# Another hand-written order of work for an audio tower's attention and mixture-of-experts layers on one core

## Chip, cores and metric

One core of a Trainium2 chip. The metric is the device time of one execution in microseconds (us). The program uses TensorE (PE: matmuls and transposes), VectorE (DVE), ScalarE (ACT), GpSimd (POOL) and SyncE (SP, which only issues DMAs).

## The reference

The input x is 8 batches of 375 tokens with 128 features; the output has 373 tokens a batch, all in fp32.

```python
# 1. token block, for each batch
h = silu(conv1x1(x, 128->64)); h = silu(conv3(h, 64->64)); h = conv1x1(h, 64->128)
y = layer_norm(h + x)
y = layer_norm(gelu(y @ wf1.T + b) @ wf2.T + b + y)
h = max over 3 neighbouring tokens of y                      # 373 tokens
# 2. attention, one head of 128, for each batch
n = normalise(h); q = (n @ Wq + bq) / sqrt(128); k = n @ Wk + bk
h = h + softmax(q @ k.T) @ n
# 3. mixture of 8 experts, the best 2 of a token are used
n = normalise(h); gate = softmax(relu(n @ gw1 + gb1) @ gw2 + gb2); w = softmax(top2(gate))
h = h + sum over e of w[:, e] * (gelu(n @ we1[e] + be1[e]) @ we2[e] + be2[e])
```

## The kernel before

All work is cut into small named pieces, such as `sc1.4` (piece `sc1` of batch 4). Each engine walks through a list that is written out by hand: `PE_ORDER`, `DVE_ORDER`, `ACT_ORDER`, `POOL_ORDER`, `SP_ORDER` (lines 55 to 117). An engine does its pieces strictly in the order of its list, and a piece waits by semaphores for what it reads. In `PE_ORDER` each piece also names, behind the colon, the PSUM bank (0 to 7) that it writes. `claim` in the TensorE program makes it wait until the last reader of that bank is done. A vector piece that can run on either engine (`l1` to `l4`, `a4`, `a7`, `b1`, `bq`, `bk`, `h1`, `pt0` to `pt2`) runs on the engine in whose list it stands. So the five lists are the whole schedule: the order, the banks and the choice between VectorE and ScalarE.

The pieces, in the order in which a batch (a1, a2, a5, g1: a pair of batches) goes through them:

- **Token block.** `a1`, `a2` (convolutions, L962, L970; the silu is made of ScalarE's th and z and a product on DVE), `a3` (L986) with the statistics of the first norm on DVE, `p1` (POOL: the inverse root of the variance, a power, L444 and L446), `l1` (the norm applied, L662 on DVE or L509 on ACT), `a4` (transpose back), `a5`, `a6` (feed-forward, L999, L1006), `p2`, `l2`, `a7`, `mp` (maximum of three, DVE), `hr` (transposes, L1018, and statistics).
- **Attention.** `p3`, `l3`, `b1` (transposes, L949), `bq`, `bk` (L1027, L1031), `sc0` to `sc2` (scores, L1037; the row maximum on DVE, the exponential on ACT, L588), `pt0` to `pt2` (transposes of the probabilities, L1044), `at` (L1055), and on DVE the division, the sum and the statistics of the fourth norm.
- **Gate.** `p4`, `l4`, `h1` (transposes, L949), `g1`, `g2` (L1070, L1076; exponential on ACT), `g3` (the best two, on DVE; a tanh on ACT), for each pair of batches.
- **Experts, sparse half.** Batches 0, 1, 4, 5 are routed. `rk` (L1084, L1085) and DVE find each token's row in a table in DRAM; `rk.0` is pair 0 (batches 0, 1) and `rk.2` pair 2 (batches 4, 5). `scat.0` to `scat.23` (POOL, L469) write the tokens there, six indirect DMAs for each batch, 12 a pair. `cnt.0` works out 19 blocks of 256 rows and their experts. Then for each block n: `lx.n` (SP, L376) loads the rows, `lw.n` (POOL, L479) the weights, `T.n` (L1126), `xT.n` (ACT), `L1.n` (L1134), `gl.n` (ACT gelu, L633), `L2.n` (L1143), `yv.n` (DVE, L917), `st.n` (SP, L381). There are 6 slots of rows and weights, and two tiles each of `xT` and `gl` results. After the last `st`, `gat.0` to `gat.23` (POOL, L491, six a batch) fetch each token's two results, `fin.0` to `fin.3` (DVE, L927 and L931) weigh and add them, `out.0` to `out.3` (SP) store. `lx.0` waits for all 24 scatters and `gat.0` for all 19 stores.
- **Experts, dense half.** For batches 2, 3, 6, 7 all 8 experts are computed: `D1.n` (64 pieces, L1110, two for each expert of each batch), `dg.n` (ACT gelu, L621), `D2.n` (32 pieces, L1117, 12 matmul instructions each), `da.n` (DVE, L871, adds one expert's weighted result), `bd` (bias), `ct` (transposed weights), `od.0` to `od.3` (store). `D2.0` to `D2.7` are batch 2, `D2.24` to `D2.31` batch 7. Three tiles hold `dg` results, so `dg` of one expert waits for `D2` three experts back.

The wait lines that matter most here:

```python
if name == "lx": ... if b == 0: wait(sp, "tab", g + 1); for m in GROUPS[g]: sp.wait_ge(s_sc[m], 16 * NI)
if name == "gat": ... for i in range(YBUF): pool.wait_ge(s_ys[i], 16 * len(range(i, last, YBUF)))
if name == "fin": dve.wait_ge(s_ga[n], 16 * NI)
```

## Time and profile before

| what | us |
|---|---|
| three executions | 274.89, 277.18, 277.21 (median 277.18) |
| the profiled execution | 274.89, of which the span of its instructions is 272.4 |
| PE busy / DVE / ACT / POOL | 243.0 / 167.7 / 151.2 / 127.5 |
| mean granted clock of TensorE | 0.975 of full speed |

The times of all rows are counted from the first instruction of the span. 2.5 us of the profiled execution lie outside the span. "PEld" is TensorE's weight loading, which overlaps its matmuls. Since the lists are strict, the n-th group of instructions of an engine in the trace is the n-th piece of its list, and each piece can be given its time.

### The profile page before, as it was taken

Reading aid. Unit: us, or ns where it says so; the run is one execution under the profiler, and the core shown is the slowest. Engines: PE = TensorE matmul, PEld = TensorE weight load, DVE = VectorE, ACT = ScalarE, POOL = GpSimd, SP = SyncE. Lnnn points to the kernel's source line nnn. Section 1 sums busy time; section 2 is a strip of 40 time slices with the busy share of each in tenths; the row PEclk is TensorE's granted clock in tenths of the full one; section 3 lists DMA queues with packets and bytes.
Section 4 is the critical chain, followed back from the end, with each engine's and each line's share of the span. In section 5 each row is a group of like instructions: output and inputs, shape, how many; then the busy total and the mean of one; then the engine's idle time right before and its main releaser. Section 6 shows DMA issues by size and latency. Waiting matters only on the chain.

```text
span 272.4 us, 5149 instructions
## 1 busy us (share of the span) xinstructions
PE 243.0 (89%) x1484; PEld 186.9 (69%) x1484; DVE 167.7 (62%) x676; ACT 151.2 (56%) x305; POOL 127.5 (47%) x211
## 2 busy tenths in 40 slices
PE   2495998997799998799999979999999999999992
PEld 0243767687458855588778649888888887887781
DVE  1059899999867998647788656522622143554562
ACT  2133978876666597423684649575855524345430
POOL 8738576525402537663035885031122027887800
PEclk9999999999799999959999999999999999999997
DMA  5759999000000001110000218466666212223211
GB/s 122 194 161 256 286 407 408 35 1 0 2 0 0 4 0 45 43 30 2 0 2 20 75 45 287 153 210 228 227 206 234 84 42 58 64 68 83 68 43 45
DMA packets 22318, 28.87 MB, mean 106 GB/s; under 512 B 5791, under 2 KB 18532, under 8 KB 22292
## 3 DMA queue, kind: packets, MB, share of 16 engines
q1 hardware_dynamic: 16132, 19.02, 21.9%
q0 software_dynamic: 5584, 9.44, 11.4%
q8 instruction: 12, 0.20, 0.3%
q10 hardware_dynamic: 576, 0.10, 0.2%
q14 instruction: 14, 0.11, 0.1%
HBM read 10.28 MB, written 11.98 MB: 82 GB/s over the span
## 4 chain that ended last, share of the span: by engine, by line
PE 60%; DVE 13%; POOL 9%; issue 7%; DMA 6%; ACT 2%; another core or an unknown queue 1%; ACTq 1%; DVEq 0%; POOLq 0%
PE PS L1117 10%; PE PS L1110 8%; PE PS L1143 7%; POOL yg L491 6%; PE PS L1134 6%; PE PS L1037 5%; PE PS L1055 4%; DMA wm_p<-in_wm 3%; DVE stat L650 3%; PE PS L1044 3%; PE PS L949 2%; PE PS L970 2%; PE PS L1027 2%; DMA yg<-ys,pos_y 2%; PE PS L1031 2%
## 5 line engine op out<-in xcount | busy, mean ns | idle before, releaser
L621 ACT ACTIVATE gd<-PS,bias 128x373 f32<-128x373 f32 x64 | 35.8, 573 | 36.2 <-PE PS L1110 29.2
L1117 PEld LDWEIGHTS PS<-w_all,gd 128*125 128x125 f32 x384 | 46.3, 192 | 8.9 <-issue 5.0
L1117 PE MATMUL PS<-w_all,gd 128*125 128x128 f32 x384 | 49.0, 279 | 1.2 <-DVE x_sb L871 1.2
L1110 PE MATMUL PS<-xt_sb,w_all 128*128 128x373 f32 x128 | 46.6, 486 | 0.0
L491 POOL DMA_INDIRECT yg<-ys,pos_y x24 | 29.3, 1220 | 19.6 <-issue 19.6
L871 DVE SCALAR_TENSOR_TENSOR x_sb<-PS,comb,x_sb 125x128 f32<-125x128 f32 x84 | 24.3, 345 | 20.6 <-PE PS L1117 12.7
L444 POOL TENSOR_TENSOR ve<-mv,eps 125x3 f32<-125x3 f32 x32 | 6.8, 211 | 64.0 <-DVE mv L654 64.0
L469 POOL DMA_INDIRECT xs<-xn,pos_x x24 | 28.8, 1201 | 12.9 <-issue 6.9
L446 POOL TENSOR_TENSOR rstd<-ve,mhalf 125x3 f32<-125x3 f32 x32 | 28.0, 875 | 2.5
L1110 PEld LDWEIGHTS PS<-xt_sb,w_all 128*128 128x128 f32 x128 | 21.9, 192 | 9.2 <-issue 2.0
L917 DVE TENSOR_TENSOR yblk<-PS,blk_w 128x256 f32<-128x256 f32 x19 | 8.1, 425 | 27.5 <-PE PS L1143 27.5
L633 ACT ACTIVATE gb_t<-PS,blk_w 128x256 f32<-128x256 f32 x38 | 16.0, 474 | 14.4 <-PE PS L1134 14.4
L479 POOL DMA_DIRECT2D blk_w<-w_all x19 | 10.4, 553 | 25.2 <-issue 18.7
L1143 PE MATMUL PS<-blk_w,gb_t 128*128 128x128 f32 x152 | 20.5, 279 | 0.1
L1134 PE MATMUL PS<-xb_t,blk_w 128*128 128x256 f32 x76 | 19.7, 384 | 0.0
L1143 PEld LDWEIGHTS PS<-blk_w,gb_t 128*128 128x128 f32 x152 | 18.5, 191 | 1.7 <-ACT gb_t L633 1.0
L1055 PEld LDWEIGHTS PS<-xn,prob_t 125*125 125x125 f32 (+1 forms) x144 | 18.0, 197 | 1.4 <-issue 0.6
L1055 PE MATMUL PS<-xn,prob_t 125*125 125x129 f32 (+1 forms) x144 | 18.3, 282 | 0.0
L1037 PE MATMUL PS<-k_t,q_t 128*125 128x373 f32 x48 | 17.3, 490 | 0.1
L588 ACT ACTIVATE prob<-PS,nmax 125x373 f32<-125x373 f32 x24 | 12.4, 572 | 6.6 <-DVE nmax L772 6.3
L970 PE MATMUL PS<-hc,wm_p 128*128 128x375 f32 x24 | 10.4, 577 | 4.6 <-DMA wm_p<-in_wm 4.6
L1134 PEld LDWEIGHTS PS<-xb_t,blk_w 128*128 128x128 f32 x76 | 13.0, 190 | 1.6 <-ACT xb_t L626 0.2
(184 smaller groups left out, 440.6 us busy)
## 6 DMA issues: line engine op xcount, KB each, us to landing
xs<-gd SPq DMA_DIRECT2D x1, 6272.0 KB, 19.3
blk_w<-w_all POOLq DMA_DIRECT2D x19, 321.0 KB, 3.0
blk_x<-xs SPq DMA_DIRECT2D x19, 128.0 KB, 2.3
ys<-yblk SPq DMA_DIRECT2D x19, 128.0 KB, 2.0
xt_sb<-in_xt SPq DMA_DIRECT2D x8, 187.5 KB, 4.9
x_sb<-in_x SPq DMA_DIRECT2D x8, 187.5 KB
out<-ob SPq DMA_DIRECT2D x8, 186.0 KB
w_all<-in_we SPq DMA_DIRECT2D x1, 1024.0 KB
```

What stands on the lines that cost most here:

```text
L446: pool.tensor_tensor(rstd[i][:, n % 2, :], ve[i][:, n % 2, :], mhalf[:], ALU.pow)\
L469: pool.indirect_dma_start(xs[g], bass.IndirectOffsetOnAxis(ap=pos_x[:, b // 2, s, i:i + 1], axis=0), xn4[:, b % XN4, j, :], None).then_inc ...
L491: pool.indirect_dma_start(yg[:, m % 2, s, j, :], None, ys[g], bass.IndirectOffsetOnAxis(ap=pos_y[:, b // 2, s, i:i + 1], axis=0))\
L621: act.activation(gd[:, k % GD, c, 0:TP], of("D1", n)[:, 0:TP], ACT.Gelu, bias=bias128[:, 2 + k % E * HC + c:3 + k % E * HC + c]).then_inc( ...
L633: last = act.activation(gb_t[n % 2][:, c, :], of("L1", n)[:, c * BLK:(c + 1) * BLK], ACT.Gelu, bias=blk_w[i][:, 2 * H + c:2 * H + c + 1])
L871: last = dve.scalar_tensor_tensor(flat(dst)[j], flat(of("D2", n)[0:P, :])[j], w[:, j, b % 2, e:e + 1], flat(h2[:, b, :])[j], ALU.mult, ALU ...
L1037: pe.matmul(f[0:P, 0:TP], q_t[:, s, OFF[j]:OFF[j] + P], k_t[:, s, :], start=True, stop=True)\
L1055: last = pe.matmul(f[0:P, j * (D + 1):(j + 1) * (D + 1)], prob_t[0:ROWS[c], s, c, OFF[j]:OFF[j] + P], xn3[0:ROWS[c], s, c, :], start=(c == ...
L1110: pe.matmul(f[:, 0:TP], w_all[:, k % E, c * 128:(c + 1) * 128], x32[:, DENSE[k // E], 0:TP], start=True, stop=True).then_inc(S["D1"], 1)
L1117: last = pe.matmul(f[0:P, j * D:(j + 1) * D], gd[:, n % GD, c, OFF[j]:OFF[j] + P], w_all[:, n % E, H + c * D:H + (c + 1) * D], start=(c == ...
L1134: last = pe.matmul(f[:, c * BLK:(c + 1) * BLK], blk_w[i][:, c * 128:(c + 1) * 128], xb_t[n % 2][:], start=True, stop=True)
L1143: last = pe.matmul(f[:, t * D:(t + 1) * D], gb_t[n % 2][:, c, t * 128:(t + 1) * 128], blk_w[i][:, H + c * D:H + (c + 1) * D], start=(c == ...
```

## The change

The five lists are replaced by five others with the same pieces. Nothing else in the kernel changes: no tile, no wait rule and no instruction of a piece. Different are the order on each engine, the PSUM banks, and the engine of some pieces. Of the 32 norm applications `l1` to `l4`, 13 stand in `DVE_ORDER` before and 6 after; the other 7 go to ACT, and for each of them POOL's `p` piece has two more short instructions. On ACT's list the change between Exp (`sc`, `g2`) and Gelu (`a5`, `dg`, `gl`), each of which loads a function table, comes 15 times before and 13 times after. Batches 6 and 7 go through their token block later, `at.7`, `h1.7` and `g1.3` stand later among the sparse blocks (behind `L1.11` and `L1.13` instead of behind `T.0`, `T.5` and `T.6`), and more of the dense half stands ahead of `L2.18`.

The middle of the diff, and the ends of the lists:

```diff
--- before.py
+++ after.py
@@ -53,66 +53,66 @@
...
 PE_ORDER = """
...
-D2.2:6 h1.5:3 D1.10:0 a7.7:7 g1.2:3 D1.11:0 D2.3:7 g2.2:0 hr.6:3 hr.7:6 D1.12:7 D1.13:0 D2.4:6 D1.14:0 D1.15:7
-D2.5:6 b1.6:3 D1.16:2 D1.17:4 bq.6:3 bk.6:1 rk.2:0 cnt.0:5 D2.6:7 D1.18:4 D1.19:1 sc0.6:0 sc1.6:4 sc2.6:1 D2.7:2
-D1.20:3 D1.21:5 D2.8:7 D1.22:5 D1.23:2 D2.9:7 b1.7:2 D1.24:5 D1.25:3 bq.7:0 bk.7:4 pt0.6:1 pt1.6:0 pt2.6:2
-sc0.7:4 sc1.7:0 sc2.7:2 at.6:1 D2.10:3 D1.26:0 D1.27:2 pt0.7:1 pt1.7:4 pt2.7:5 D2.11:3 D1.28:5 D1.29:4 T.0:3
-at.7:5 T.1:3 L1.0:4 T.2:3 L1.1:2 T.3:0 L2.0:4 L1.2:2 T.4:4 h1.6:0 L2.1:3 L2.2:2 L1.3:3 T.5:2 h1.7:4 L1.4:0 T.6:2
...
-L1.18:3 L2.17:0 ct.3:1 L2.18:3 bd.2:1 bd.3:3 D2.13:0 D1.32:3 D1.33:1 D2.14:0 D1.34:1 D1.35:3 D2.15:0 D2.16:3
...
+D1.0:0 D1.1:6 b1.4:1 D1.2:2 bq.4:1 bk.4:3 D1.3:5 h1.3:4 D1.4:3 g1.1:4 g2.1:4 sc0.4:1 sc1.4:4 sc2.4:7 rk.0:0
+b1.5:6 a6.6:2 bq.5:6 bk.5:0 a6.7:3 sc0.5:0 sc1.5:1 sc2.5:4 pt0.4:7 pt1.4:6 pt2.4:5 D1.5:7 at.4:6 ct.0:0 ct.1:5
+pt0.5:4 pt1.5:1 pt2.5:0 bd.0:4 at.5:0 D2.0:4 D1.6:7 D1.7:5 h1.4:6 D2.1:0 D2.2:5 a7.6:2 D2.3:4 h1.5:2 D1.8:0
+a7.7:3 g1.2:2 D1.9:4 D1.10:3 g2.2:2 D1.11:0 hr.6:3 D2.4:4 D1.12:3 D1.13:0 D1.14:2 D1.15:5 D2.5:6 D2.6:0 D2.7:5
+rk.2:2 cnt.0:3 b1.6:7 D1.16:1 bq.6:7 bk.6:1 D1.17:2 D1.18:1 D1.19:2 D1.20:1 D1.21:2 sc0.6:7 sc1.6:2 sc2.6:4
+hr.7:1 bd.1:6 D2.8:3 D1.22:1 D1.23:7 D2.9:2 D2.10:4 D1.24:5 D1.25:7 D1.26:3 D1.27:5 D2.11:2 D1.28:4 D1.29:5
+b1.7:3 pt0.6:4 pt1.6:2 pt2.6:5 bq.7:4 at.6:5 T.0:4 bk.7:2 L1.0:4 T.1:3 D2.12:7 L2.0:3 L1.1:2 T.2:3 T.3:7 sc0.7:4
+sc1.7:5 L2.1:2 h1.6:7 L1.2:3 T.4:7 L1.3:2 L2.2:3 L1.4:7 L2.3:3 sc2.7:2 L2.4:3 T.5:7 T.6:1 D2.13:0 L1.5:1 T.7:2
+pt0.7:5 pt1.7:0 L1.6:3 pt2.7:0 D1.30:5 T.8:2 D1.31:0 D2.14:7 L2.5:3 L2.6:5 L1.7:3 T.9:5 L1.8:0 L2.7:3 T.10:5
+L1.9:7 L2.8:5 T.11:3 L2.9:7 L1.10:3 L1.11:7 at.7:5 L2.10:7 L2.11:3 T.12:0 T.13:2 D1.32:1 L1.12:5 L1.13:1 T.14:3
+L2.12:5 L2.13:1 h1.7:5 L1.14:3 g1.3:5 T.15:1 D1.33:7 L2.14:1 g2.3:5 L1.15:1 T.16:7 D1.34:5 D2.15:3 L2.15:5
+T.17:7 L1.16:1 D1.35:7 D1.36:3 T.18:2 D1.37:0 L1.17:4 L2.16:2 L1.18:7 L2.17:4 ct.2:3 L2.18:7 ct.3:0 bd.2:3
+D2.16:7 D2.17:3 D1.38:0 D1.39:7 D2.18:4 D1.40:7 D1.41:0 D2.19:3 D2.20:0 D1.42:7 D1.43:3 D1.44:4 D1.45:7 D2.21:3
...
 """
 DVE_ORDER = """
...
-mp.3 da.3 g2.2 hr.6 hr.7 da.4 g3.2 da.5 rk.2 cnt.0 da.6 da.7 sc0.6 sc1.6 da.8 sc2.6 l3.7 da.9 b1.7 bq.7 bk.7
-pt2.6 sc0.7 sc1.7 sc2.7 at.6 da.10 pt0.7 da.11 at.7 l4.6 yv.0 yv.1 yv.2 h1.7 yv.3 g2.3 yv.4 yv.5 yv.6 g3.3 cw.3
-da.12 yv.7 yv.8 yv.9 yv.10 yv.11 yv.12 yv.13 yv.14 yv.15 yv.16 yv.17 yv.18 bd.2 bd.3 da.13 da.14 da.15 da.16
...
+hr.4 at.3 g3.0 hr.5 bq.4 g2.1 sc0.4 l3.5 sc1.4 sc2.4 rk.0 bq.5 a6.6 g3.1 pt1.4 sc0.5 cw.1 sc1.5 sc2.5 at.4 a6.7
+bd.0 at.5 da.0 l2.6 da.1 a7.6 da.2 da.3 mp.3 g2.2 hr.6 g3.2 l3.6 rk.2 cnt.0 bq.6 da.4 da.5 sc0.6 sc1.6 hr.7
...
+yv.16 yv.17 yv.18 bd.2 da.16 da.17 da.18 da.19 da.20 fin.0 da.21 da.22 da.23 bd.3 fin.1 da.24 da.25 da.26 fin.2
...
 ACT_ORDER = """
...
-hr.4 l4.2 g2.0 h1.2 l2.6 hr.5 bq.4 g3.0 bk.4 l4.3 dg.0 dg.1 dg.2 g1.1 dg.3 dg.4 dg.5 sc0.4 b1.5 sc1.4 sc2.4 g2.1
...
+a5.3 dg.0 dg.1 dg.2 dg.3 b1.5 dg.4 g2.1 bk.5 sc0.4 sc1.4 sc2.4 g3.1 pt0.4 pt2.4 sc0.5 sc1.5 sc2.5 ct.0 pt0.5
+pt1.5 pt2.5 ct.1 dg.5 l4.4 dg.6 h1.4 dg.7 l4.5 l2.7 h1.5 a7.7 g1.2 dg.8 dg.9 dg.10 dg.11 hr.6 g2.2 dg.12 g3.2
...
+dg.26 dg.27 l3.7 dg.28 dg.29 b1.7 pt1.6 pt2.6 bq.7 xT.0 gl.0 xT.1 l4.6 gl.1 xT.2 xT.3 h1.6 gl.2 xT.4 gl.3 gl.4
+sc0.7 xT.5 xT.6 sc1.7 sc2.7 xT.7 pt0.7 pt1.7 gl.5 gl.6 xT.8 dg.30 dg.31 gl.7 xT.9 gl.8 xT.10 gl.9 xT.11 gl.10
...
 POOL_ORDER = """
...
-p2.5 p1.7 p4.0 p3.2 p4.1 p3.3 p4.2 p3.4 p2.6 p4.3 p3.5 scat.0 scat.1 scat.2 scat.3 scat.4 scat.5 scat.6 scat.7
-scat.8 p4.4 scat.9 scat.10 scat.11 p4.5 p2.7 p3.6 p3.7 scat.12 scat.13 scat.14 scat.15 scat.16 scat.17 scat.18
-scat.19 scat.20 scat.21 scat.22 scat.23 lw.0 lw.1 lw.2 lw.3 lw.4 p4.6 lw.5 p4.7 lw.6 lw.7 lw.8 lw.9 lw.10 lw.11
...
+p4.0 p3.2 p4.1 p3.3 p1.6 p1.7 p4.2 p3.4 p4.3 p3.5 scat.0 scat.1 scat.2 scat.3 scat.4 scat.5 scat.6 scat.7 scat.8
+scat.9 scat.10 p4.4 scat.11 p2.6 p4.5 p2.7 p3.6 scat.12 scat.13 scat.14 scat.15 scat.16 scat.17 scat.18 scat.19
+scat.20 scat.21 scat.22 scat.23 p3.7 lw.0 lw.1 lw.2 lw.3 lw.4 lw.5 p4.6 lw.6 lw.7 lw.8 lw.9 lw.10 lw.11 lw.12
+lw.13 lw.14 lw.15 p4.7 lw.16 lw.17 lw.18 gat.0 gat.1 gat.2 gat.3 gat.4 gat.5 gat.6 gat.7 gat.8 gat.9 gat.10
...
 SP_ORDER = """
...
-out.0 out.1 od.2 out.2 out.3 od.3
...
+st.5 st.6 lx.15 lx.16 st.7 lx.17 st.8 st.9 lx.18 st.10 st.11 st.12 st.13 st.14 od.1 st.15 st.16 st.17 st.18
+out.0 od.2 out.1 out.2 out.3 od.3
...
```


## Rows read from the trace of the kernel before

**Rows 1.** Windows: stretch; length, busy us (instructions) per engine; PEclk, DMA share, GB/s
```profile
38.00:62.80 24.80, 23.25 (x156) 18.04 (x153) 23.44 (x88) 20.02 (x45) 12.76 (x33) 1.00 0.42 169
62.80:98.40 35.60, 31.93 (x189) 23.20 (x189) 29.45 (x132) 23.18 (x47) 10.84 (x28) 0.95 0.00 1
98.40:123.40 25.00, 22.10 (x115) 16.84 (x116) 16.87 (x79) 13.95 (x27) 16.65 (x16) 0.86 0.14 33
123.40:143.10 19.70, 19.66 (x123) 14.88 (x121) 16.31 (x84) 12.37 (x23) 4.57 (x10) 1.00 0.00 1
143.10:171.60 28.50, 26.10 (x157) 20.13 (x158) 19.56 (x70) 17.80 (x30) 18.80 (x20) 1.00 0.37 116
171.60:219.10 47.50, 47.44 (x324) 41.24 (x323) 15.78 (x67) 28.99 (x72) 8.53 (x17) 1.00 0.55 184
219.10:257.60 38.50, 37.95 (x237) 29.65 (x237) 18.71 (x63) 15.99 (x28) 28.20 (x24) 1.00 0.26 66
```

**Rows 2.** Chain that ended last: start us, us, what
```profile
60.72 2.01 PE PS L1055 x18
...
82.13 2.00 PE PS L1055 x18
...
140.53 1.26 PE PS L1110 x4
...
263.01 3.96 PE PS L1117 x36
```

**Rows 3.** Groups by line: xcount | busy us, mean ns of one | idle before
```profile
L469 POOL DMA_INDIRECT xs<-xn,pos_x x24 | 28.8, 1201 | 12.9 <-issue 6.9 <-DVE pos_x L844 6.0
...
L446 POOL TENSOR_TENSOR rstd<-ve,mhalf 125x3 f32<-125x3 f32 x32 | 28.0, 875 | 2.5
...
L509 ACT ACTIVATE xn<-x_sb,nmr,rstd 125x128 f32<-125x128 f32 x15 | 6.3, 489 | 1.6 <-POOL nmr L453 1.4
...
L621 ACT ACT_TABLE_LOAD x5 | 6.4, 1283 | 3.7 <-PE PS L1117 3.6
```

**Rows 4.** Timeline 98 to 124 us: start us, us, engine, line [idle before]
```profile
98.41 0.39 PE L1084 MATMUL PS<-mask,before 125*125 125x48 f32 x2
...
100.67 1.32 POOL L469 DMA_INDIRECT xs<-xn,pos_x  x1 [0.23 <-issue]
...
115.65 0.19 POOL L444 TENSOR_TENSOR ve<-mv,eps 125x3 f32<-125x3 f32 x1 [1.71 <-DVE mv L654]
...
123.40 0.48 PE L949 MATMUL PS<-ident,xn 125*128 125x125 f32 x3
```

**Rows 5.** Timeline 143 to 172 us, PE, POOL and SP's queue
```profile
143.08 0.39 PE L1084 MATMUL PS<-mask,before 125*125 125x48 f32 x2
...
145.04 1.25 POOL L469 DMA_INDIRECT xs<-xn,pos_x  x1 [6.00 <-DVE pos_x L844]
...
161.54 1.19 POOL L469 DMA_INDIRECT xs<-xn,pos_x  x1 [0.30 <-issue]
...
166.29 7.07 SPq L376 DMA_DIRECT2D blk_x<-xs  x6
...
171.61 0.38 PE L1126 MATMUL PS<-ident,blk_x 128*128 128x128 f32 x2
```

**Rows 6.** Timeline 218 to 268 us, the end
```profile
218.00 1.13 PE L1143 MATMUL PS<-blk_w,gb_t 128*128 128x128 f32 x8
...
222.39 1.30 POOL L491 DMA_INDIRECT yg<-ys,pos_y  x1 [12.56 <-issue]
...
257.48 1.21 POOL L491 DMA_INDIRECT yg<-ys,pos_y  x1 [0.30 <-issue]
...
261.50 0.88 DVE L927 SCALAR_TENSOR_TENSOR acc<-yg,w_top,x_sb 125x128 f32<-125x128 f32 x3 [1.44 <-DMA yg<-ys,pos_y]
...
262.85 4.10 PE L1117 MATMUL PS<-w_all,gd 128*125 128x128 f32 x36
...
266.99 0.87 DVE L871 SCALAR_TENSOR_TENSOR ob<-PS,comb,x_sb 125x128 f32<-125x128 f32 x3 [0.45 <-PE PS L1117]
```

More of the change, by code:

```diff
@@ L76 @@
-D2.25:3 D1.56:5 D1.57:1 D2.26:0 D1.58:1 D1.59:5 D2.27:0 D1.60:5 D1.61:1 D2.28:0 D1.62:1 D1.63:5 D2.29:3 D2.30:5
-D2.31:3
+a1.0:0 a2.0:0 a3.0:0 a1.1:1 a3.1:2 a1.2:2 a2.1:0 bf.0:2 a4.0:1 a2.2:3 a4.1:0 a3.2:1 a1.3:2 a3.3:3 a5.0:0 a6.0:0
+a6.1:3 a4.2:2 a3.4:1 a3.5:4 a4.3:5 a7.0:0 a7.1:3 a5.1:5 a4.4:3 a6.2:5 hr.0:3 hr.1:0 a4.5:4 a6.3:1 a5.2:4 a2.3:0
+a7.2:5 a6.4:4 b1.0:3 b1.1:5 bq.0:3 bk.0:5 bq.1:2 bk.1:1 sc0.0:5 sc1.0:2 sc2.0:4 a7.3:1 a6.5:3 sc0.1:1 sc1.1:5
+sc2.1:2 pt0.0:4 pt1.0:0 pt2.0:6 a7.4:4 at.0:6 hr.2:5 a3.6:1 pt0.1:2 pt1.1:4 pt2.1:0 a7.5:3 a3.7:7 at.1:0 hr.3:3
@@ L78 @@
+D1.46:7 D1.47:4 D1.48:0 D2.22:7 D2.23:3 bd.3:0 D1.49:7 D1.50:4 D1.51:0 D1.52:7 D2.24:4 D2.25:7 D1.53:0 D1.54:4
+D1.55:3 D2.26:0 D1.56:3 D1.57:4 D1.58:7 D1.59:3 D2.27:4 D2.28:3 D2.29:7 D1.60:4 D1.61:3 D1.62:0 D1.63:4 D2.30:3
+D2.31:4
 """
 DVE_ORDER = """
[L80 to L82 removed]
@@ L88 @@
-da.17 fin.0 da.18 da.19 da.20 fin.1 da.21 da.22 da.23 da.24 fin.2 da.25 da.26 da.27 fin.3 da.28 da.29 da.30
-da.31
+a1.0 a2.0 a3.0 a3.1 a1.1 a1.2 bf.0 a4.0 a2.1 a3.2 a3.3 a2.2 a6.0 a6.1 a3.4 a3.5 a7.0 a7.1 mp.0 a1.3 a6.2 hr.0
+hr.1 l2.2 be1.0 a6.3 a7.2 a6.4 bq.0 bq.1 bk.1 sc0.0 sc1.0 sc2.0 a7.3 mp.1 sc0.1 sc1.1 sc2.1 a6.5 a2.3 at.0 pt2.1
+a7.5 hr.2 at.1 l4.0 hr.3 bq.2 mp.2 sc0.2 sc1.2 sc2.2 a3.6 a3.7 pt1.2 pt0.2 sc0.3 sc1.3 sc2.3 at.2 pt1.3 g2.0
+hr.4 at.3 g3.0 hr.5 bq.4 g2.1 sc0.4 l3.5 sc1.4 sc2.4 rk.0 bq.5 a6.6 g3.1 pt1.4 sc0.5 cw.1 sc1.5 sc2.5 at.4 a6.7
@@ L90 @@
+bd.0 at.5 da.0 l2.6 da.1 a7.6 da.2 da.3 mp.3 g2.2 hr.6 g3.2 l3.6 rk.2 cnt.0 bq.6 da.4 da.5 sc0.6 sc1.6 hr.7
+sc2.6 bd.1 da.6 da.7 da.8 da.9 da.10 da.11 pt0.6 at.6 bk.7 da.12 yv.0 sc0.7 sc1.7 yv.1 yv.2 yv.3 sc2.7 da.13
+yv.4 pt2.7 da.14 yv.5 yv.6 yv.7 yv.8 yv.9 at.7 yv.10 yv.11 l4.7 yv.12 yv.13 yv.14 g2.3 da.15 g3.3 yv.15 cw.3
+yv.16 yv.17 yv.18 bd.2 da.16 da.17 da.18 da.19 da.20 fin.0 da.21 da.22 da.23 bd.3 fin.1 da.24 da.25 da.26 fin.2
+da.27 da.28 da.29 fin.3 da.30 da.31
 """
 ACT_ORDER = """
-a1.0 a2.0 a1.1 a2.1 a1.2 a4.1 a1.3 a5.0 a2.2 l1.2 l1.3 a4.2 l2.0 l2.1 a5.1 l1.4 a2.3 l1.5 hr.0 hr.1 a4.4 a4.5
@@ L98 @@
[L98 to L102 removed]
+a1.0 a2.0 a1.1 l1.0 a1.2 l1.1 a2.1 a2.2 a4.1 a1.3 a5.0 l1.2 l1.3 a4.2 l2.0 l2.1 a4.3 l1.4 a5.1 a4.4 l1.5 hr.0
@@ new lines @@
+hr.1 a4.5 a5.2 l3.0 l3.1 b1.0 b1.1 l2.3 bk.0 l2.4 a2.3 sc0.0 sc1.0 sc2.0 pt0.0 pt1.0 pt2.0 a7.4 sc0.1 sc1.1
+sc2.1 l2.5 pt1.1 pt0.1 hr.2 l3.2 hr.3 b1.2 h1.0 l4.1 bk.2 h1.1 l3.3 sc0.2 b1.3 sc1.2 sc2.2 bq.3 bk.3 g1.0 pt2.2
+l1.6 sc0.3 sc1.3 sc2.3 l1.7 pt0.3 pt2.3 hr.4 a4.6 g2.0 l4.2 a4.7 h1.2 l3.4 hr.5 b1.4 l4.3 g3.0 bk.4 h1.3 g1.1
+a5.3 dg.0 dg.1 dg.2 dg.3 b1.5 dg.4 g2.1 bk.5 sc0.4 sc1.4 sc2.4 g3.1 pt0.4 pt2.4 sc0.5 sc1.5 sc2.5 ct.0 pt0.5
+pt1.5 pt2.5 ct.1 dg.5 l4.4 dg.6 h1.4 dg.7 l4.5 l2.7 h1.5 a7.7 g1.2 dg.8 dg.9 dg.10 dg.11 hr.6 g2.2 dg.12 g3.2
```

40 lines of the change are left out of this document (8 added, 32 removed).

## Prediction

> **What bounds the kernel now.** I read the windows first, cut at the stages, then the chain that ended last, then the timeline at the places where a stage begins. The windows [rows 1] show TensorE (PE) busy nearly throughout. PE is busy 47.44 of 47.50 us while the sparse blocks run (171.6 to 219.1) and 37.95 of 38.50 us behind them. It idles 1.55 us in 38 to 62.8, 3.67 in 62.8 to 98.4, 2.90 in 98.4 to 123.4, 0.04 in 123.4 to 143.1 and 2.40 in 143.1 to 171.6, 10.6 us in all. Its granted clock is 0.95 and 0.86 in the second and third of these, which is time at the lower level. DVE, with 23.44 of 24.80 and 29.45 of 35.60 us, is the engine that PE waits on most between 38 and 98.
>
> The end has two paths, and they are balanced [rows 6]. `L2.18`, the last sparse matmul group, begins at 218.00 and takes 1.13, so it ends at 219.13. Then the first gather is issued at 222.39 and the 24th at 257.48. Its data let `fin.3` begin at 261.50, 42.4 us behind `L2.18`; the pieces of `fin.3` end at about 263.3, which is 44.2 behind it. Beside that PE works off what is left of the dense half: 19 D2, 32 D1 and two `bd`. The chain [rows 2] gives the price of one: three D2 in 3.96 us, so 1.32 each, two D1 in 1.26, so 0.63 each. That makes 19 x 1.32 + 32 x 0.63 + 1.3 = 46.5 us. PE's last three D2 begin at 262.85, the last `da` begins at 266.99 and takes 0.87, and 4.5 us of storing follow (272.4 - 267.9). So behind `L2.18` come 48.7 us of work and 4.5 of storing, 53.3 in all.
>
> **The change: the sum.** The pieces are the same, so PE's work is the same. What differs is where it stands.
>
> Behind `L2.18` there are now 16 D2 (`D2.16` to `D2.31`), 26 D1 and two `bd`: 16 x 1.32 + 26 x 0.63 + 1.3 = 38.8 us. That is 7.7 us less (3 D2, 6 D1). But the gathers haven't become faster: `gat.0` still waits for all stores. 24 of them and the landing still take 42.4 us, and `fin.3` ends at 44.2 us behind `L2.18`. DVE's new list has `fin.3` ahead of `da.30` and `da.31`, so two `da` of 0.87 follow: 45.9 us, then 4.5 of storing, together 50.4 instead of 53.3. So of 7.7 us taken off the end the time can get back only 2.9. The rest is PE waiting for DVE: DVE stands at `fin.1` and `fin.2` until their gathers land, and `D1.54`, `D1.60` need banks that `da.24`, `da.27` behind them must free.
>
> From `T.0` to the end of `L2.18` the old list took 219.13 - 171.61 = 47.5 us [rows 5, 6], full of work. The new one has 11.2 us more there: the 7.7, and `bk.7`, the three `sc` and three `pt` of batch 7 (3.5 us) that stood ahead of `T.0`. I take 58.7 us. Bounds: 56 if the fill removes the small waits that the old stage has, 62 if the two pairs of table loads inside it (`sc0.7`/`gl.5`, `g2.3`/`gl.16`, where the old one has a single pair) are not covered. One load is 1.283 us [rows 3]; ACT is busy only 28.99 of 47.50 us there [rows 1] and D2 or D1 pieces stand beside each load, so I take them as covered.
>
> So the new kernel is even with the old one if `T.0` begins at 272.4 - 50.4 - 58.7 = 163.3, 8.3 us earlier than the 171.61 of now. All turns on that.
>
> **When does T.0 begin?** I followed the new lists by hand, op by op, each at its duration in the trace and at its waits: data, bank, place in its list.
>
> *Up to `rk.0`.* The new list defers 5 to 6 us of token-block work of batches 6 and 7, and DVE is relieved of 7 norms. But PE doesn't wait for DVE's sum, it waits for round trips PE, DVE, POOL, ACT, PE, and a norm on ACT costs three times 0.489 overlapped, 1.27 us, and two more POOL instructions. `at.0` comes at 60.5 by my steps (now: 60.72 [rows 2]). `at.1` comes about 2.4 us later than now, since two `pt` and two `a3` stand ahead of it. `at.2` comes at 81.6 (now about 82.0 [rows 2]), and `g2.1` at 97.4. `rk.0` however stands behind `sc2.4`, whose bank 7 is held by `a5.3`. That needs `g1.1` on ACT (ends 97.3), a table load (1.28) and itself (0.57): 99.2. Then `sc2.4` 0.63 and its row maximum on DVE ahead of `rk.0`: PE's `rk.0` at 100.1, the first scatter at 102.75, against 98.41 and 100.67 [rows 4]. So this stretch loses 2 us.
>
> The Trainium skill, ScalarE: Activation LUTs, What ACT_TABLE_LOAD costs, puts a drain of about 1.38 us on top of each load, 2.66 us a switch. By it the scatters would begin 1.4 us later still. In this trace a switch shows the 1.283 us alone.
>
> *`rk.0` to `rk.2`.* A scatter comes every 1.50 us (1.201 and 0.30 of idle [rows 3]). POOL's new list has `scat.0` to `scat.10` ahead of `p4.4`: 102.75 + 16.2 = 118.95. Then `p4.4` with four instructions 1.7, `l4.4` on ACT 1.3: `h1.4` at 122.0 (now 123.40 [rows 4]). PE reaches it at 118.3 and waits 3.7 us. Next `scat.11`, `p2.6`, `p4.5` and `l4.5`: `h1.5` at 126.6, `l2.7` ahead of its copy on ACT, `g1.2` at 128.6, `g2.2` at 130.6. From `g2.2` to `rk.2` both lists have 9.3 us of PE work, and it covers `g3.2`: `rk.2` at 139.9, against 143.08 [rows 5]. That is 3.2 us earlier.
>
> *`rk.2` to `T.0`.* First scatter 2.0 us behind it as now, 12 of them 17.7 us, to 159.6. SP begins `lx.0` 3.6 us behind the last scatter's end (161.54 + 1.19 to 166.29 [rows 5]), 163.2, and the rows land 2.5 later: `T.0` not ahead of 165.7. PE gets there later: `bq.6` behind `cnt.0` on DVE costs 1.1 us, and `p3.7` now stands behind `scat.23`, so `l3.7` is done at 162.5 and `b1.7`, reached at 160.3, waits 2.3. Then `pt`, `bq.7` and `at.6` (2.0): `T.0` at about 167.3. With 0.1 to 0.2 us that I left out on some hops I take **168.0**. Bounds: 163 if each of my waits is half as long; 172 as now, if nothing is won.
>
> Sum: 168.0 + 58.7 + 50.4 = 277.1 us of span, 4.7 more than 272.4. The profiled execution has 2.5 us outside its span: 279.6 against its 274.89. The median shown, 277.18, is 2.3 above the profiled one; by it the same shift gives 281.9. I predict **280.8**, between the two, a kernel slower by 1.7%. About 1% is what a measurement of this kernel tells from no change.
>
> **The rivals.**
>
> *A, relief of DVE wins.* Before `rk.2` the new list has 16 us less DVE work (my sum over the pieces), and DVE is 95% busy in 38 to 62.8 and 83% in 62.8 to 98.4 [rows 1]. If PE's waits there follow DVE's load and not the round trips, much of what PE loses up to 143 goes: 8.2 us idle and, by the clocks 0.95 and 0.86, some 5 us of lost speed. Two thirds are 8.7 us. `T.0` also stands behind 3.5 us less work: 171.6 - 3.5 - 8.7 = 159.4. Then 159.4 + 58.7 + 50.4 = 268.5, with 2.5 outside 271.0, by the median 273.3. For it: DVE's share. Against it: `rk.0` and `p4.4` wait for ACT and POOL, not DVE.
>
> *B, no change.* Half of that relief comes, `T.0` at 163 to 165, and the earlier start pays for the 7.7 us that moved ahead of the gathers. 274.9 to 277.2. The mechanism that decides is the 163.3 worked out above.
>
> *C, the clock falls.* The trace has the lower level (1.2 instead of 2.4 GHz, granted 0.86 in the mean of 98.4 to 123.4 [rows 1]) where PE idled 2.90 us in 25. 0.14 of 25 us, twice, is 7 us at half speed, so 3.5 us of work lost. The new order has a wait of 3.7 us in one piece ahead of `h1.4`. If the clock falls there for as long, and PE has work then, 280.8 + 3.5 = 284.3. The Trainium skill, TensorE: Matmul & The Clock Gate, Part 1: The HAM clock gate, says that PE's clock is held at half by default and activity lifts this; the trace agrees in the two stages that idled most, and by that rule C happens. I left it out of the sum because most of that stretch waits for POOL's scatters anyhow.
>
> **How the numbers follow.** Forecast 0.47 (own range 278 to 283.5), C 0.18, B 0.18, A 0.17. Range 273.5 to 286.0: it takes in B, the edge of A and C. Faster by over 1%: A, 0.17. Within 1%: B and the edge of the forecast, 0.21. Slower: 0.62.
>
> **What would show it.** In the profile after: first scatter at 102 to 104, `h1.4` behind the eleventh scatter with PE idle 3 us or more ahead of it (clock below 1 there is C); `rk.2` near 140; `T.0` near 168; `L2.18` ending near 227; the gathers unchanged at 1.5 us each and `fin.3` 42 us behind `L2.18`; PE idle 3 to 6 us between the gathers' begin and the end, where now it idles about 2 (48.7 less 46.5). I am wrong if `T.0` begins ahead of 164, or if `L2.18` ends ahead of 222, or if the end behind `L2.18` is shorter than 50 us.

## The result, and the profile after

The changed kernel takes 288.39 us in the median of 4 runs (287.29 to 289.76), the kernel before 276.55 in the same comparison (274.89 to 277.21): ratio 1.0441, 95% interval 1.037 to 1.0511. The forecast had 280.8 and a range up to 286.0. Direction right, size not: of the profiled executions' spans, 287.7 against 272.4, the change took 15.3 us and not 4.7.

The windows of the kernel after, cut at the same stages as in [rows 1]:

```profile
0.00:38.00 38.00, 22.31 (x85) 12.49 (x86) 13.39 (x46) 15.95 (x32) 23.29 (x58) 0.89 0.75 225
38.00:67.80 29.80, 26.73 (x155) 20.66 (x155) 23.49 (x89) 20.44 (x46) 12.53 (x34) 0.91 0.36 141
67.80:107.50 39.70, 35.82 (x218) 26.05 (x219) 31.16 (x145) 30.07 (x68) 15.93 (x40) 1.00 0.01 1
107.50:129.40 21.90, 17.93 (x127) 14.71 (x125) 15.29 (x80) 13.38 (x28) 15.96 (x16) 0.98 0.14 33
129.40:149.80 20.40, 20.40 (x126) 17.63 (x127) 12.31 (x63) 12.71 (x25) 4.96 (x12) 0.86 0.02 4
149.80:177.20 27.40, 25.23 (x139) 17.35 (x138) 16.06 (x62) 16.35 (x29) 17.89 (x20) 1.00 0.26 75
177.20:236.30 59.10, 58.57 (x388) 48.95 (x387) 22.49 (x91) 36.41 (x83) 10.96 (x22) 1.00 0.50 173
236.30:287.70 51.40, 41.61 (x259) 33.77 (x256) 22.06 (x75) 15.37 (x27) 29.21 (x24) 0.95 0.22 58
```

The clock column now has its low values in other rows: in the two of the head (0.89, 0.91) and behind `h1.4` (0.86), no longer in 62.8 to 123.4. PE is 58.57 of 59.10 us busy in the sparse stage and 41.61 of 51.40 behind it, where it was busy 37.95 of 38.50 up to the last gather.

The chain that ended last shows `at.0` at 67.83, where it was 60.72 [rows 2], and dense pieces at two prices:

```profile
67.83 2.23 PE PS L1055 x18
...
88.88 2.00 PE PS L1055 x18
...
130.25 5.12 PE PS L1117 x24
135.72 1.32 PE PS L1117 x12
139.09 1.45 PE PS L1110 x4
```

24 matmuls of the dense half take 5.12 us at 130.25, 12 take 1.32 five us later: 0.21 us each, then 0.11. The first is the lower clock.

The costs of single operations stayed what they were [rows 3]; scatter, `rstd` and norm on ScalarE:

```profile
L469 POOL DMA_INDIRECT xs<-xn,pos_x x24 | 28.8, 1199 | 18.6 <-DVE pos_x L844 12.0 <-issue 6.6
L446 POOL TENSOR_TENSOR rstd<-ve,mhalf 125x3 f32<-125x3 f32 x32 | 27.5, 860 | 2.5
...
L509 ACT ACTIVATE xn<-x_sb,nmr,rstd 125x128 f32<-125x128 f32 x18 | 7.6, 483 | 9.1 <-POOL nmr L453 9.0
```

The timeline from `rk.0` to `h1.4`, which answers to [rows 4]:

```profile
107.46 0.32 PE L1084 MATMUL PS<-mask,before 125*125 125x48 f32 x2
...
109.95 1.32 POOL L469 DMA_INDIRECT xs<-xn,pos_x  x1 [5.41 <-DVE pos_x L844]
...
126.23 0.21 POOL L444 TENSOR_TENSOR ve<-mv,eps 125x3 f32<-125x3 f32 x1
...
128.05 1.26 ACT L509 ACTIVATE xn<-x_sb,nmr,rstd 125x128 f32<-125x128 f32 x3 [5.35 <-POOL nmr L453]
...
129.37 0.88 PE L949 MATMUL PS<-ident,xn 125*128 125x125 f32 x3 [3.83 <-ACT xn L509]
```

`p4.4` is behind the eleventh scatter and PE stands idle for 3.83 us ahead of `h1.4` (forecast 3.7). From 107.46 to 129.37 are 21.9 us, as forecast, only 7.4 us later than forecast.

From `rk.2` to `T.0`, answering to [rows 5]; the row at 172.50 is `b1.7` waiting for the norm that `p3.7` delayed:

```profile
149.75 0.32 PE L1084 MATMUL PS<-mask,before 125*125 125x48 f32 x2
...
172.50 0.54 PE L949 MATMUL PS<-ident,xn 125*128 125x125 f32 x3 [1.64 <-ACT xn L509]
...
177.20 0.38 PE L1126 MATMUL PS<-ident,blk_x 128*128 128x128 f32 x2
```

And the end, answering to [rows 6]:

```profile
235.13 1.13 PE L1143 MATMUL PS<-blk_w,gb_t 128*128 128x128 f32 x8
...
239.53 1.29 POOL L491 DMA_INDIRECT yg<-ys,pos_y  x1 [18.70 <-issue]
...
264.22 2.07 PE L1110 MATMUL PS<-xt_sb,w_all 128*128 128x373 f32 x4 [2.38 <-DVE x_sb L871]
...
274.55 1.21 POOL L491 DMA_INDIRECT yg<-ys,pos_y  x1 [0.30 <-issue]
...
278.04 0.88 DVE L927 SCALAR_TENSOR_TENSOR acc<-yg,w_top,x_sb 125x128 f32<-125x128 f32 x3 [1.98 <-DMA yg<-ys,pos_y]
...
280.74 0.87 DVE L871 SCALAR_TENSOR_TENSOR ob<-PS,comb,x_sb 125x128 f32<-125x128 f32 x3
```

`gat.0` comes 3.27 us behind the end of `L2.18` (3.26 before), `fin.3` 41.8 behind it (42.4 before). With nine dense pieces fewer the gathers are no faster; PE waits at `D1.54` for a bank that `da.24` frees only behind `fin.1`. The stores end 6.0 us behind the last `da`, where it was 4.5.

Stage by stage, in us of span (from the start of one piece to that of the next; the last two columns meet at the end of `L2.18`):

| | to at.0 | at.0 to rk.0 | rk.0 to h1.4 | h1.4 to rk.2 | rk.2 to T.0 | T.0 to L2.18's end | rest |
|---|---|---|---|---|---|---|---|
| before | 60.6 | 37.9 | 25.0 | 19.7 | 28.5 | 47.5 | 53.2 |
| forecast | 60.5 | 39.6 | 21.9 | 17.9 | 28.1 | 58.7 | 50.4 |
| after | 67.8 | 39.6 | 21.9 | 20.4 | 27.4 | 59.1 | 51.4 |

Four of seven stages came out within 0.7 us. One, the head, missed by 7.3, and the clock behind `h1.4` cost 2.5, the tail 1.0. None of the forecast's three signs of being wrong came (`T.0` ahead of 164, `L2.18` ending ahead of 222, an end under 50 us): all three watched for a kernel faster than forecast, and the miss was on the other side.

### The profile page after: what moved, and what is told of

It is laid out like the page before. It is cut to its first block, busy times and chain, and to the rows that moved or that the text cites. A ratio compares the mean times of both kernels' runs of the same rounds, so it can differ in the third digit from the quotient of the medians.

```text
span 287.7 us, 5162 instructions
## 1 busy us (share of the span) xinstructions
PE 248.6 (86%) x1484; PEld 191.6 (67%) x1484; DVE 156.2 (54%) x646; ACT 160.7 (56%) x333; POOL 130.7 (45%) x225
## 3 DMA queue, kind: packets, MB, share of 16 engines
q1 hardware_dynamic: 16132, 19.02, 20.4%
## 4 chain that ended last, share of the span: by engine, by line
PE 43%; POOL 22%; issue 15%; DVE 7%; DMA 5%; ACT 3%; POOLq 2%; ACTq 1%; DVEq 0%
POOL xs L469 10%; POOL yg L491 9%; PE PS L1143 6%; PE PS L1134 5%; PE PS L970 4%; PE PS L1117 4%; PE PS L1055 3%; PE PS L1037 3%; DMA wm_p<-in_wm 3%; PE PS L1110 3%; PE PS L949 2%; POOL rstd L446 2%; PE PS L1006 2%; PE PS L1007 2%; PE PS L986 2%
## 5 line engine op out<-in xcount | busy, mean ns | idle before, releaser
L1117 PEld LDWEIGHTS PS<-w_all,gd 128*125 128x125 f32 x384 | 48.5, 201 | 3.8 <-issue 0.6
L469 POOL DMA_INDIRECT xs<-xn,pos_x x24 | 28.8, 1199 | 18.6 <-DVE pos_x L844 12.0
L444 POOL TENSOR_TENSOR ve<-mv,eps 125x3 f32<-125x3 f32 x32 | 7.6, 238 | 57.7 <-DVE mv L654 57.6
L446 POOL TENSOR_TENSOR rstd<-ve,mhalf 125x3 f32<-125x3 f32 x32 | 27.5, 860 | 2.5
L1055 PEld LDWEIGHTS PS<-xn,prob_t 125*125 125x125 f32 (+1 forms) x144 | 16.7, 187 | 2.6 <-issue 2.2
L1055 PE MATMUL PS<-xn,prob_t 125*125 125x129 f32 (+1 forms) x144 | 17.7, 276 | 0.7 <-ACT prob_t L594 0.3
L970 PE MATMUL PS<-hc,wm_p 128*128 128x375 f32 x24 | 11.9, 649 | 5.8 <-DMA wm_p<-in_wm 4.9
L949 PE MATMUL PS<-ident,xn 124*128 124x124 f32 (+1 forms) x48 | 8.4, 289 | 8.0 <-ACT xn L509 7.5
## 6 DMA issues: line engine op xcount, KB each, us to landing
xs<-gd SPq DMA_DIRECT2D x1, 6272.0 KB, 19.2
```

Source lines behind the costliest of these rows:

```text
L446: pool.tensor_tensor(rstd[i][:, n % 2, :], ve[i][:, n % 2, :], mhalf[:], ALU.pow)\
L469: pool.indirect_dma_start(xs[g], bass.IndirectOffsetOnAxis(ap=pos_x[:, b // 2, s, i:i + 1], axis=0), xn4[:, b % XN4, j, :], None).then_inc ...
L970: last = pe.matmul(f[:, 0:T], wm_p[:, k, :], hc1[:, k:k + T], start=(k == 0), stop=(k == 2))
L1055: last = pe.matmul(f[0:P, j * (D + 1):(j + 1) * (D + 1)], prob_t[0:ROWS[c], s, c, OFF[j]:OFF[j] + P], xn3[0:ROWS[c], s, c, :], start=(c == ...
L1117: last = pe.matmul(f[0:P, j * D:(j + 1) * D], gd[:, n % GD, c, OFF[j]:OFF[j] + P], w_all[:, n % E, H + c * D:H + (c + 1) * D], start=(c == ...
```

## The experiments

Fifteen kernels ran, in four groups on four chips. A ratio is always to the kernel before in its own group; that kernel took 269.19 us (first group), 276.09 (second), 270.09 (third) and 270.42 (fourth). A hybrid takes the pieces that started ahead of a given time from one set of lists and the rest from the other; only the join in PE's list is shown.

### First group: where the first 50 us went

**h33**: the old lists up to `a3.4`, then the new ones.

```diff
 PE_ORDER
-a1.0:0 a2.0:0 a3.0:0 a1.1:1 ... a5.0:0 a6.0:0 a6.1:3 a4.2:2 a3.4:1 a3.5:4
+a1.0:0 a2.0:0 a1.1:1 a3.0:0 ... a5.0:1 a2.2:4 a6.0:1 a6.1:4 a3.4:3 a4.2:2 a3.5:4
```

> The new lists, with the first pieces (up to a6.1, a3.4 on TensorE and what reads them) in the old order, banks and engines. Theory H (the new head costs: in the trace of after a6.0 begins 5.2 us later than before, rk.0 9.1 us later, T.0 5.6 us later): a6.0 back at 30.6, and 5 to 8 us of the 15.3 us of span come back, span 280 to 283. Rival G (what costs is the 7.7 us of dense work that moved ahead of the gathers and the waits in the middle; the head's delay would be hidden later by the scatters): under 2 us come back, span 286 to 288.

**swap**: new lists, `a1.1` put back ahead of `a3.0`.

```diff
-a1.0:0 a2.0:0 a3.0:0 a1.1:1 a3.1:2 a1.2:2
+a1.0:0 a2.0:0 a1.1:1 a3.0:0 a3.1:2 a1.2:3
```

> The new lists with one thing put back: a1.1 ahead of a3.0 on TensorE and VectorE (a1.2 in bank 3 so that it does not wait for a3.1's reader). Theory H1 (TensorE, left without a piece while a2.0's silu is made, drops to the lower clock at 19.3, and all of the head follows): the clock stays at the upper level to 36, a6.0 4 to 5 us earlier, span 281 to 284. Rival H2 (the head is late because the norms l1.0 and l1.1 moved to ScalarE with two more GpSimd instructions each): a6.0 under 1.5 us earlier, span 286 or more.

**tail**: new lists, the nine dense pieces back behind `L2.18`, the old order from there on.

```diff
-... T.6:1 D2.13:0 L1.5:1 ... D1.32:1 L1.12:5 ... D1.37:0 L1.17:4 L2.16:2 L1.18:7 L2.17:4 ct.2:3 L2.18:7 ct.3:0 bd.2:3 D2.16:7
+... T.6:1 L1.5:1 ... L1.12:5 ... L1.17:4 L2.16:2 L1.18:7 L2.17:4 ct.2:3 L2.18:7 ct.3:0 bd.2:1 bd.3:3 D2.13:0 D1.32:3
```

> The new lists, but D2.13 to D2.15 and D1.32 to D1.37 stand behind L2.18 again as in the old lists, with the old order from bd.2 on. Theory E (work ahead of the gathers costs its full length, and the end gives back 2.9 us of 7.7): L2.18 ends 7 to 7.7 us earlier (229), the end behind it 53 to 54 us, span 282.5 to 283.5. Rival: the dense pieces had covered waits of the sparse blocks for ScalarE's table loads, so L2.18 ends only 3 to 5 us earlier and the span is 285 to 288.

**nh40**: the new lists up to 40 us, then the old ones.

```diff
-... a5.0:1 a2.2:4 a6.0:1 a6.1:4 a3.4:3 a3.5:0
+... a5.0:0 a6.0:0 a6.1:3 a4.2:2 a3.4:3 a3.5:0
```

> The other way round: the new order up to 40 us (a6.1, a4.2 on TensorE), then the old lists. Theory H: span 272.4 plus 5 to 7 us, 277 to 279.5. Rival G: 272 to 274.

Measured: h33 286.29 us, ratio 1.0640 (1.0617 to 1.0664); swap 285.31, 1.0601 (1.0566 to 1.0636); tail 287.0, 1.0678 (1.0643 to 1.0713); nh40 282.23, 1.0459 (1.0413 to 1.0504). None of the undone parts brought the kernel back, and all four ratios were above the 1.0441 of the whole change, nh40's inside its interval. That could only be read with the changed kernel itself on the same chip, which the first group lacked. Its profiles did help. The median of tail is of executions from 283.11 to 288.05 us, and its profile is of the fastest, which by itself is 1.052 of the kernel before. In `tail`, whose lists up to 150 us are those of the changed kernel, `at.0` starts at 63.94 and not at 67.83, with the low clock at 32.1 and 42.3 us (3.4 us each) instead of 19.2 (6.8 us), 36.3 and 46.6. So 3.4 of the 7.3 us are there without any low clock between 15 and 32 us. Of the rest 3.5 lie ahead of `a6.0` (35.77 against 32.31), where the clock was low in one and not in the other. `swap` has `at.0` at 64.66 and so gains nothing over `tail` from the step that I had priced highest, `a1.1` behind `a3.0`: PE's wait ahead of `a3.0` falls from 1.97 to 0.64 us, but there are 1.23 ahead of `a1.2`, 0.94 ahead of `a2.2` and 0.79 ahead of `a3.2` (in tail 0.80 ahead of `a1.2` and 0.70 ahead of `a2.1`). In h33 the old head costs 26.0 us from the first matmul to `a6.0`, as before, and its `at.0` at 64.89 has two other reasons: the input lands 1.9 us later in that execution (first matmul at 6.63 instead of 4.7), and `a6.0` to `at.0` still takes 32.2 instead of 29.9 us, with 5.1 us of idle PE in it instead of 1.6, 3.73 of them in one wait for ScalarE ahead of `a3.5`, right behind the join.

Of the expectations, h33's span (283.8) lies between H and G. swap's `a6.0` (33.08) is 2.7 us ahead of the changed kernel's, between H1 and H2, and nh40's span (280.9) is above H. In tail `L2.18` ends 8.5 us earlier than in the changed kernel (227.75 against 236.26), but 3.9 of that are there at `at.0`. From `T.0` to the end of `L2.18` it takes 57.0 us, only 2.1 less, with 5.0 us of idle PE, so its rival is nearer than E.

### Second group: the whole head, the wait at h1.4, and the base

**after2**: the changed kernel unaltered, no edit.

> The changed kernel once more, unaltered, beside its variants on one chip. Theory W (the cost of the new lists is in their order, and the clock only adds to it or not from one execution to the next): the ratio lies between 1.04 and 1.07; at.0 starts between 63.9 (as in the run named tail, which has the same lists up to there) and 67.8 us (as in the first profile of the changed kernel), and the stretch T.0 to L2.18 is 57.9 us again, within 0.3. Rival K (the clock is the whole of the miss): in an execution without low clock at 19 to 27 us and at 128 to 136 us the span comes down to 281 us or less and the ratio below 1.03.

**before2**: the kernel before unaltered, no edit.

> The kernel before once more, with a profile on the same chip as its variants. Theory W: the starts of its pieces agree with the first profile within 0.5 us wherever the clock is the same: at.0 at 60.5, T.0 at 171.6 less what the low clock at 115.6 to 122.4 us had cost there (up to 3.4 us). If this chip shows 269 us again, the 5.7 us that it is below the first profile's 274.9 to 277.2 are one or two stretches of low clock fewer, in the middle or behind 218 us. Rival: the difference between the chips is in the transfers or the gathers, and the stretch from L2.18 to the end is shorter than 54.4 us by 3 us or more at the same clock.

**h62**: the old lists up to and with `at.0`, then the new ones.

```diff
-... pt2.0:6 a7.4:4 at.0:6 hr.2:5 a3.6:1 pt0.1:2
+... pt0.1:4 pt1.1:2 pt2.1:5 at.0:7 a7.4:4 hr.2:5 a7.5:3
```

> All lists of before up to the pieces that started ahead of 62.5 us (at.0 among them), the new order for all behind. Theory H (the new order of the head costs 3.4 us at full clock, and more where the idle TensorE lets the clock fall): at.0 starts at 60.5 within 0.7, and every piece behind it 3.4 us or more earlier than in the changed kernel of the same chip: L2.18 starts near 224 to 226, span 276 to 279 us, time 0.985 of the changed kernel's. Rival S (the head only moves waiting: what is gained up to at.0 is lost again ahead of h1.4, b1.7 or T.0, because POOL's scatters set those starts): T.0 starts within 1 us of the changed kernel's and the time is within 0.5% of it.

**p44**: new lists, `p4.4` four scatters earlier on POOL.

```diff
-scat.7 scat.8 scat.9 scat.10 p4.4 scat.11
+scat.7 p4.4 scat.8 scat.9 scat.10 scat.11
```

> The new lists with one piece moved on POOL's list alone: p4.4 behind scat.7 instead of behind scat.11 or later, so that h1.4 need not wait for the scatters. Theory P (the wait for p4.4 is a real stop of TensorE of 3.8 us, and more by the clock that falls behind it): h1.4 starts 3 to 4 us earlier than in the changed kernel of the same chip, TensorE has less than 1 us idle ahead of it, no low clock between 120 and 140 us; rk.2 is 2 to 4 us earlier. Rival Q (POOL's scatters behind it set p3.7, b1.7 and T.0): T.0 starts within 1 us of the changed kernel's and the time is within 0.5% of it, as the idle time only moves to b1.7 or to T.0.

Measured: after2 289.42 us, 1.0583 (1.0427 to 1.0739); before2 273.78 in one run; h62 286.74, 1.0493 (1.0353 to 1.0634); p44 289.26, 1.0609 (1.0496 to 1.0722). Theory W holds: `at.0` of after2 at 68.58 (0.8 above the bound I had given), `T.0` to `L2.18` 57.5 us (0.1 below the bound); and a time of 288 to 289 us comes again. The intervals of this group are wide, as the kernel before itself took 270.86 to 279.44 us there. K isn't borne out: `swap`, the changed kernel but for one step, has no low clock at either place and a span of 283.5, above K's 281. `tail` has none there either and 280.5, but 283.11 us are 1.052 of the kernel before, not under 1.03. before2 is as W had it: `at.0` at 60.94, `T.0` at 169.76, 1.85 us earlier than in the first profile, with the clock low for 3.4 us at 116.4 instead of 6.8 at 115.6; its stretch behind the start of `L2.18` (55.1 us) is no shorter, against the rival. The old head brings `at.0` 5.2 us forward (63.34 against 68.58), of which 3.5 are left at `T.0`, 3.4 at `L2.18` (231.06 against 234.45) and 2.7 at the end. S had at most 1 us at `T.0`, H had a time of 0.985 of the changed kernel's; it is 0.991, with single times that overlap (284.56 to 288.01 and 286.51 to 290.3). Neither holds as it stood.

p44 didn't test what it was made for. In this execution of the kernel the clock fell at 122.8, ahead of the place where the wait would have been:

```profile
125.19 4.24 PE L1054 MATMUL PS<-xn,prob_t 125*125 125x129 f32 x18
129.22 1.67 PE L1116 MATMUL PS<-w_all,gd 128*125 128x128 f32 x12
130.72 1.42 PE L1109 MATMUL PS<-xt_sb,w_all 128*128 128x373 f32 x4
131.98 0.49 PE L948 MATMUL PS<-ident,xn 125*128 125x125 f32 x3
```

In this timeline of PE the 18 matmuls of `at.5` take 4.24 us (2.23 in the first profile of after), and PE comes to `h1.4` without a wait at 131.98; in after2, with the clock low at 122.3, it is 132.00, without a wait too. So here the low clock takes the place of the wait, and costs somewhat more: `rk.0` to `rk.2` takes 41.3 us in after2 and 41.0 in p44, 39.8 in the executions without a fall there. `T.0` is at 176.96 against 176.92, so nothing is won by the move; but with no wait ahead of `h1.4` in either execution, that decides neither P nor Q.

### Third group: the parts behind the middle

**nh68**: new lists up to `at.0`, then the old ones.

```diff
-... pt0.1:4 pt1.1:2 pt2.1:5 at.0:7 hr.2:3 a7.4:5
+... pt2.0:6 a7.4:4 at.0:6 a3.6:1 a3.7:0 a4.6:1 pt0.1:4
```

> The new order of every piece that starts ahead of 67.9 us (at.0 is the first of before's rest), the old order behind: the head of the change alone. Theory H2 (the head alone costs 3.4 us at full clock, and 7 where TensorE's clock comes up late, as in the profiles of the changed kernel): at.0 starts at 64 to 68.8 us, everything behind it keeps its old distances (at.0 to the end 211 us, less the low clock), span 275 to 280 us, ratio to the kernel before 1.013 to 1.027. Rival S (the rest takes the delay up in its waits of 3.7 and 2.9 us ahead of rk.0 and h1.4): ratio under 1.008.

**dense**: the old lists, the nine dense pieces alone moved ahead of `L2.18` (banks 6 and 7, which the old stage leaves free), with `dg.32` to `dg.37` and `da.13` to `da.15` among `gl` and `yv`.

```diff
-... L1.9:5 T.11:3 L2.8:1 L1.10:5 ... T.18:3 L2.15:0 L1.17:1 L2.16:0 L1.18:3 L2.17:0 ct.3:1 L2.18:3 bd.2:1 bd.3:3 D2.13:0
+... L1.9:5 D2.13:7 T.11:3 L2.8:1 D2.14:6 L1.10:5 ... T.18:3 L2.15:0 L1.17:1 D1.37:7 L2.16:0 L1.18:3 L2.17:0 ct.3:1 L2.18:3 bd.2:1 bd.3:3 D2.16:3
```

> The lists of before with nine dense pieces alone moved ahead of L2.18, as the change has them: D2.13 to D2.15 and D1.32 to D1.37, with their dg and da. Theory E (TensorE has no idle time in the sparse stage, so they add their 7.7 us there, and the tail gives back only what its gathers do not hold): L2.18 starts 7.7 us later than in the kernel before (224 to 226 us), the stretch behind it takes 52 to 52.6 us instead of 54.4, span 276.5 to 278.5, ratio 1.018 to 1.025. Rival F (the tail has 7.7 us less to do and ends so much earlier): ratio within 0.5% of 1.

**h148**: old lists up to 148 us, then the new ones.

```diff
-... D2.7:5 rk.2:2 cnt.0:3 b1.6:7 ... sc0.6:7 sc1.6:2 sc2.6:4 hr.7:1 bd.1:6 D2.8:3
+... D1.19:1 sc0.6:0 sc1.6:4 sc2.6:1 D2.7:5 D1.20:1 D1.21:2 D2.8:3
```

> All lists of before up to 148 us (rk.2 and cnt.0 among them), the new order behind: the change in the sparse stage and the tail alone. Theory M (the middle of the new order costs little; seven pieces moved behind T.0, the dense pieces moved ahead of L2.18 and idle time between them make the miss): T.0 starts at 166 to 170 us, T.0 to L2.18 takes 57 to 58 us instead of 46.4, the rest 52.5 to 54, span 277 to 281, ratio 1.022 to 1.033. Rival N (the loss comes from ahead of rk.2): ratio under 1.015.

**h148tail**: as h148, the nine dense pieces back behind `L2.18`.

```diff
-... T.6:1 D2.13:0 L1.5:1 ... D1.37:0 L1.17:4 ... L2.18:7 ct.3:0 bd.2:3 D2.16:7
+... T.6:1 L1.5:1 ... L1.17:4 ... L2.18:7 ct.3:0 bd.2:1 bd.3:3 D2.13:0 D1.32:3
```

> As h148, but the nine dense pieces stand behind L2.18 in the old order, with the old tail. What is then left of the change is the order between 148 us and L2.18, with seven pieces of the last attention block behind T.0. Theory M2 (the sparse stage then waits for its transfers about 5 us, as in the run named tail, so that taking 7.7 us of dense work out of it saves only 2 us): T.0 to L2.18 takes 55 to 56 us with 4 to 5 us of idle TensorE, the tail 54 us, and the time is within 0.5% of h148's. Rival: the idle time in the run named tail came from its own head and middle, L2.18 starts 7 us earlier than in h148, and the time is that of the kernel before within 1%.

Measured: nh68 289.09 us, 1.0676 (1.0609 to 1.0743); dense 280.4, 1.0342 (1.0264 to 1.0420); h148 280.18, 1.0377 (1.0307 to 1.0447); h148tail 278.67, 1.0310 (1.0254 to 1.0366).

nh68 tells nothing of the head: `at.0` is at 68.15, but right behind the join the old order needs norms of pieces that the new head had put off (`at.0` to `rk.0` takes 52.8 us, 5.7 of them one wait for ScalarE, and the clock is low for 20.5 us). nh40 has the same flaw at its own join (`a6.1` to `a7.0` 13.2 us). A hybrid is only as good as its seam.

dense is the surprise. The windows of its sparse stage and its end, and those of before2 under them:

```profile
171.10:228.50 57.40, 54.77 (x371) 47.28 (x371) 18.38 (x76) 31.19 (x76) 8.52 (x17) 1.00 0.46 156
228.50:281.30 52.80, 43.45 (x257) 33.72 (x256) 22.08 (x75) 14.90 (x26) 29.23 (x24) 0.91 0.24 61
```

```profile
169.76:217.28 47.52, 47.45 (x324) 41.26 (x323) 15.78 (x67) 28.96 (x72) 8.53 (x17) 1.00 0.56 188
217.28:271.30 54.02, 47.62 (x304) 37.68 (x304) 24.75 (x84) 18.23 (x32) 29.39 (x24) 0.99 0.23 59
```

The nine pieces lengthen the stage by 9.9 us (PE is busy 7.3 us more, as the old order had no room, and 2.6 us of new waits come on top, for `xb` and `gb` from ScalarE, 1.3 us each) and shorten the rest by 1.2. The profiled execution is one of 283.31 us, 2.9 above the median; what it has over the others begins in its head (`at.0` at 64.85), and the stage has full clock in both. The rows of the rest show why it keeps its length: PE is busy for 4.2 us less, but idle 9.4 of 52.8 us (6.4 of 54.0 in before2) at a clock of 0.91. Nine pieces moved cost 3.4% by themselves; E had said 1.8 to 2.5, F zero.

h148 puts the price of everything behind 148 us at 3.8%; M's lengths hold (`T.0` at 166.7, 57.3 us to `L2.18`), its ratio of 1.022 to 1.033 was too low. But taking the same nine pieces out of it again gains only 0.7% (1.5 us), and the two intervals overlap. The window of h148tail from `T.0` to `L2.18`:

```profile
168.73:225.20 56.47, 51.76 (x340) 42.85 (x339) 19.88 (x81) 33.49 (x77) 9.65 (x19) 1.00 0.45 154
```

PE idles 4.7 us in the stage, and the table of its waits there says for whom (us in total, times, longest):

```profile
PE PS L1141 <- ACT xb_t L624: 2.2, 2, 1.7
PE PS L1141 <- ACT gb_t L631: 1.5, 2, 0.8
PE PS L1132 <- ACT xb_t L624: 0.9, 2, 0.6
```

ScalarE is busy 33.5 us there and 29.0 in before2: the exponentials of batch 7 (`sc`, `pt`) stand among `xb_t` and `gb_t`, which the block matmuls need. So M2 holds in its sizes (55.3 us with 4.7 idle, 0.5% in time) and not in its cause: it had PE wait for transfers, and PE waits for ScalarE. And the two parts aren't additive: in the new order the dense pieces fill some 4.6 us of waits (4.7 of idle PE against 0.1 in h148) that the move of batch 7 made; in the old order there was nothing to fill.

### Fourth group: the waits of the head

**after3**: the changed kernel unaltered, no edit.

> The changed kernel unaltered, as the base of fill2 and fill3 on this chip. a5.0 to a6.0 takes 2.95 us with 2.1 us of it idle, a6.0 to at.0 31.6 to 32.1 us, low clock twice 3.4 us between 34 and 52 us; ratio 1.055 to 1.062.

**fill2**: new lists, `a2.2` back between `a5.0` and `a6.0` on PE and behind `a5.0` on ScalarE, `a7.1` behind `a5.1`.

```diff
-a4.0:1 a2.2:3 a4.1:0 a3.2:1 a1.3:2 a3.3:3 a5.0:0 a6.0:0 ... a7.0:0 a7.1:3 a5.1:5
+a4.0:1 a4.1:0 a3.2:1 a1.3:2 a3.3:3 a5.0:0 a2.2:4 a6.0:0 ... a7.0:0 a5.1:5 a7.1:3
```

> The new lists with a2.2 put back between a5.0 and a6.0 (TensorE and ScalarE) and a7.1 behind a5.1. Theory G (these waits are what the new head costs from a4.0 on): 1.9 us of work fills the 2.1 us ahead of a6.0, so that a6.0 starts as late as in the changed kernel less 0 to 0.5 us relative to a5.0's end of work, but all up to it is 1.9 us earlier: from the first matmul to a6.0 1.5 to 2 us less, a7.0 to a7.1 without its 1.1 to 1.6 us; at.0 2.5 to 3.5 us earlier than in after3 at like clock, and the time 0.989 to 0.993 of after3's. Theory C (the low clock at 36 to 50 us hangs on these waits): no low clock there any more. Rival S: at.0 earlier, but the wait is found again ahead of rk.0 or h1.4, and the time is within 0.3% of after3's.

**fill3**: as fill2, and `a1.1` ahead of `a3.0`.

```diff
-a1.0:0 a2.0:0 a3.0:0 a1.1:1 a3.1:2 a1.2:2
+a1.0:0 a2.0:0 a1.1:1 a3.0:0 a3.1:2 a1.2:3
```

> As fill2, and a1.1 put back ahead of a3.0 (as in the run named swap), a1.2 in bank 3. Theory G: one more wait of 2.0 to 2.2 us is filled with 1.9 us of work; at.0 a further 0.5 to 2 us earlier than in fill2 and near 61 us; if the late rise or early fall of the clock ahead of 27 us hangs on that wait, there is less low clock ahead of 30 us than in after3 and fill2. Rival: as swap against tail, nothing is gained (within 0.5 us at at.0).

The rows that led to them are of `tail`, PE and ScalarE around `a6.0`; the same place of h148, which has the old head, under them:

```profile
29.36 0.85 PE L998 MATMUL PS<-xt_sb,wf_p 128*64 128x375 f32 x4
...
30.30 1.28 ACT L558 ACT_TABLE_LOAD   x1 [0.55 <-PE PS L998]
...
31.60 0.57 ACT L558 ACTIVATE f<-PS,bias 128x375 f32<-128x375 f32 x1
...
32.31 0.76 PE L1005 MATMUL PS<-wf_p,f 128*125 128x128 f32 x2 [2.10 <-ACT f L558]
```

```profile
27.66 0.85 PE L997 MATMUL PS<-xt_sb,wf_p 128*64 128x375 f32 x4
28.45 2.16 PE L968 MATMUL PS<-hc,wm_p 128*128 128x375 f32 x6
28.61 1.28 ACT L557 ACT_TABLE_LOAD   x1 [1.39 <-PE PS L997]
29.90 0.57 ACT L557 ACTIVATE f<-PS,bias 128x375 f32<-128x375 f32 x1
...
30.62 0.46 PE L1004 MATMUL PS<-wf_p,f 128*125 128x128 f32 x2
```

In both a table load and `f` lie between `a5.0` and `a6.0`, 2.96 us from start to start. The old order has `a2.2` (2.16 us) in it, the new one nothing, so PE idles 2.10.

Measured: after3 288.13 us, 1.0655 (1.0580 to 1.0731); fill2 287.09, 1.0612 (1.0511 to 1.0713); fill3 288.87, 1.0682 (1.0605 to 1.0759). fill2's wait ahead of `a6.0` is gone, and PE is idle up to `at.0` for 18.6 us, in after3 for 17.1: 1.07 us ahead of `a4.1`, 1.34 ahead of `a3.2` and 1.16 ahead of `a7.0` came in its place, and the wait of 1.56 ahead of `a7.1` became one of 1.67 ahead of `a5.1`. This is PE's row at `a3.2` and the filled place:

```profile
27.48 0.92 PE L985 MATMUL PS<-we_p,hc 128*125 128x128 f32 x6 [1.34 <-DVE hc L692]
...
30.74 2.16 PE L969 MATMUL PS<-hc,wm_p 128*128 128x375 f32 x6
32.91 0.46 PE L1005 MATMUL PS<-wf_p,f 128*125 128x128 f32 x2
```

`at.0` starts at 64.49 against 66.40 in after3, at less low clock, and the times differ by less than their scatter. G is not borne out: a wait that is filled with a neighbour's work opens another one. C isn't either: of the two low stretches of after3 (35.0 and 45.2 us, 3.4 each) fill2 has one, at 43.4, and fill3 has 10.2 us from 43.3. fill3 gains nothing over fill2 in time, as the rival said; its `at.0` at 69.99 can't be set against 64.49, with 17.0 us of low clock ahead of it instead of 6.8.

## Why the forecast was wrong, point by point

**"`at.0` comes at 60.5 by my steps": the step that failed.** Five executions with the new head have it at 63.94, 66.40, 67.83, 68.58 and 68.85 (tail, after3, after, after2, p44; mean 67.1); six with the old one at 60.56, 60.57, 60.94, 61.48, 63.34 and 64.85 (before, h148, before2, h148tail, h62, dense; mean 62.0). At least 3.4 us of it come without the clock having fallen ahead of 32 us (`tail` against before): 1.7 us up to `a6.0` and 1.7 from there to `at.0`, of which idle PE is 1.8 and 1.5. Up to `a6.0` PE has the same pieces in both lists, so this half is the order alone. From `a6.0` to `at.0` the new list has six pieces fewer and one more, 3.3 us of work less by their durations in h148. These are the windows of before and tail there:

```profile
30.61:60.56 29.95, 28.40 (x188) 22.01 (x189) 28.03 (x105) 24.52 (x55) 17.33 (x44) 1.00 0.60 231
32.31:63.94 31.63, 28.55 (x166) 22.48 (x167) 23.50 (x89) 22.61 (x51) 13.38 (x37) 0.90 0.52 204
```

PE is as busy in tail as in before, although it has less to do: the clock of 0.90 takes what the put-off pieces had given. Whether this stretch would be shorter at full clock no run shows, as all five executions have the low clock in it; in fill2 it is low for about 3.2 us less and the stretch takes 31.6 us all the same, with 1.3 us more of idle PE. My hand schedule set the pieces that are put off against the longer round trips. As I read it, they were put off out of places where they had covered round trips, and fewer pieces in a stretch bound by round trips is not a shorter stretch. The waits in the traces bear that out (2.10 us ahead of `a6.0`, 1.97 ahead of `a3.0`); fill2 and fill3, which filled them, won nothing, so it is argued and not shown. The rest of the 7.3 is the clock. With the new head it is low for twice 3.4 us between 32 and 52 us in all five executions, with the old one never between 34 and 70, and up to 27 us it is low longer too, mostly. Which wait of the head pulls it down stays open: fill2 and fill3 filled three of them and the low clock stayed.

**"`rk.0` 2 us later" and what lies up to it.** `at.0` to `rk.0` was forecast at 39.6 us and measured 39.63 or 39.64 in all five. Right, as was the cause (`sc2.4` behind `a5.3`).

**The gain in the middle was a fall of the clock.** I forecast `rk.0` to `rk.2` at 39.8 against 44.7 us, a gain of 4.9. The new lists do take 39.7 to 39.8 us (tail, swap, h33, after3) when the clock stays up. But so do the old ones: 39.5 to 40.1 in dense, h148, h148tail, nh40 and nh68. With the clock low for 3.4 us there it is 43.0 (before2), with 6.8 us 44.7 (before). What I booked as the merit of the new order was the clock that had fallen in the one execution of before that I had, and which I had taken into every term from that execution's rows. The forecast then left C out, and so the new order had full clock by assumption. On the chips where the kernel before is at 270 us this is probably why the ratio is 1.066 and not 1.044: h148, whose lists are the old ones up to there, comes to `rk.2` 4.6 us earlier than the first profile. No profile of the kernel before itself was taken on those chips.

**Rival C happened**, in the first profile much as it was described: 3.83 us of idle PE up to 129.37, the lower level at 128.5 to 135.3 us, and 2.5 us lost up to `rk.2`. I had priced it at 3.5. It isn't bound to this wait: of ten executions with the new middle six have a fall between 118 and 129 us, four (h33, swap, tail, after3) have none, with 3.6 to 3.8 us of idle PE from `rk.0` to `h1.4` as well. It costs 0.5 to 2.5 us up to `rk.2` (40.3 to 42.3 against 39.8).

At the start the clock comes up at different times, too: in tail it is at the higher level from 15 us, in after2 only from 27, and from the first matmul to `a6.0` these two take 27.5 and 31.6 us. The Trainium skill, TensorE: Matmul & The Clock Gate, Part 1: The HAM clock gate, says that the slow stretch at a kernel's start differs from run to run, by its phase there; the executions of one list here agree. It also puts the cost of the ramp under 1% of a typical span. Here two executions of the same head differ by 4.0 us in it, 1.4% of the span; the measurement decides.

**The two table loads in the sparse stage, "taken as covered".** Right in size: 58.7 forecast, 59.1, 58.7 and 58.8 measured (after, after2, after3). By a load of 1.28 us and nothing more: the row of `tail` has the load begin at 30.30 and its function at 31.60. The Trainium skill, ScalarE: Activation LUTs, What ACT_TABLE_LOAD costs, adds a drain of about 1.38 us; the trace doesn't show it here either.

**"The time can get back only 2.9" of the 7.7 us** taken off the end: the limit was right, the size of two terms not. The rest behind `L2.18` took 51.4 to 53.3 us in the changed kernel instead of 50.4 (before: 53.2 and 54.0). The last `da` ends 45.4 us behind `L2.18` (forecast 45.9), but the storing that I had put at 4.5 us takes 6.0. These are the last stores, of `out.3` and `od.3`:

```profile
279.86 0.25 SPq L390 DMA_DIRECT2D out<-ob  x1
...
281.64 0.25 SPq L390 DMA_DIRECT2D out<-ob  x1
```

They are issued 1.8 us apart; in before it was 4.6 (263.32 and 267.89). All ten executions with the new end take 5.8 to 6.1 us from the last `da` on, all seven with the old end 4.5. That the later stores queue behind the earlier ones is argued; no run moved them alone. The second term is the landing of the last block's store, `st.18`, which `gat.0` waits for. It is issued 0.5 us behind the end of `L2.18` in every execution; this is the row of after and that of after3, the last number being the us until it has landed:

```profile
ys<-yblk SPq DMA_DIRECT2D x1, 128.0 KB, 1.7
```

```profile
ys<-yblk SPq DMA_DIRECT2D x1, 128.0 KB, 3.9
```

Where it takes 1.7 us, `gat.0` begins 3.3 us behind `L2.18` and the rest takes 51.4 us (after, p44, fill2); where it takes 3.2 to 3.9, `gat.0` begins 4.7 to 5.5 us behind it and the rest takes 52.9 to 53.5 (after2, after3, swap, h33, h62, h148, fill3). With the old end it is 1.7 in all seven. Why it lands late stays open. It is not TensorE's clock, which isn't low between `L2.18` and PE's last matmul in after3, h33 and fill3 (late), nor in p44 and fill2 (on time).

**A (relief of DVE)** did not happen: DVE is busy 156 instead of 168 us (before2), and PE's waits are as long. Nor was DVE what PE waited for most between 38 and 98 us, as the forecast had read it: in the trace of before PE waits there 3.5 us for ScalarE and 1.5 for DVE.

What the whole comes to, in the medians: 3.8% stand behind 148 us (h148), and the nine dense pieces by themselves cost 3.4% (dense). The rest is ahead of it: 3.4 to 8 us in the head and 1.8 from `at.0` to `rk.0`, less 0.6 to 1.1 from `rk.2` to `T.0`. No version beat the kernel before; the nearest is h148tail at 1.0310.

## What to carry to other kernels

Before a forecast takes a stage's length from a profile, see whether the clock fell in it; compare both lists at the same clock, or book a later fall for the new one too. In a stretch where PE waits for round trips, work taken out need not shorten it: price each gap by what still stands in it, and expect a filled gap to open another. Work moved from behind a transfer-bound tail into a stage without idle time costs its whole length there and gives back little at the end; move it only as far as there are waits to fill.

## What the hardware showed that I had not expected

- The clock at the start. In tail, after and after3 PE is at the higher level from about 15 us (and low again for 6.8 us from 19.2 and 17.9 in the last two), in after2, p44 and nh40 only from 27 us, with the same lists: six matmuls of `a2.1` take 3.41 us in after2 and 2.16 in tail. The clock column of the windows shows 1.00 for after2 up to 27 us, as the record begins only there; the durations tell it.
- The kernel before took 276.55, 269.19, 276.09, 270.09 and 270.42 us in five comparisons, 2.7% apart, the changed one 288.39, 289.42 and 288.13, 0.4% apart. In the second group single executions of the kernel before went from 270.86 to 279.44 us. The ratio of one and the same change reads 1.0441, 1.0583 and 1.0655.
- Six runs of `tail` had a granted clock of 0.977 to 0.984 each and took 283.11 to 288.05 us. The mean clock doesn't explain that; the profile, taken of the 283.11, can't show what the others did, and it stays open.
